# Self attention: projecting the second keys, and their activations, ahead of a group's first key scores

## The edit

In each group's turn TensorE projects the next group's second keys directly after its first keys, before the key scores of steps 0 and 1; it stood between steps 1 and 2. The rotation of `p_work` follows: `k2` is the second use of a turn, and the turned `ka` the third. ScalarE does `make_ka`, the tanh and the rescale, directly after its copy of the first keys and before the exponentials of steps 0 and 1; it stood between those of steps 5 and 6.

```diff
@@ -174,7 +174,7 @@
             q_ahead = (b, g) < (BATCH - 1, GROUPS - 2)
             ma = (b, g) > (0, 0)
             fill = PROJ_TURNS if (b, g) == (0, 0) else OUTS if g == 1 and b > 0 else X_TURNS if g == 2 and b < BATCH - 1 else []
-            return (["k"] * k_ahead + ["ka"] * ma + ["k2"] * k_ahead + ["y", "near0", "far", "near1", "near2"] * ma
+            return (["k", "k2"] * k_ahead + ["ka"] * ma + ["y", "near0", "far", "near1", "near2"] * ma
                     + fill[0:1] + ["near3"] * ma + fill[1:] + ["q"] * q_ahead)
 
         USE = {}
@@ -608,12 +608,11 @@
                         turn_max(b, g)
                         if after:
                             project(*next_, "k")
+                            project(*next_, "k2")
                         key_scores(b, g, 0)
                         key_scores(b, g, 1)
                         if some:
                             turn_ka(*prev, at)
-                        if after:
-                            project(*next_, "k2")
                         key_scores(b, g, 2)
                         key_scores(b, g, 3)
                         if some:
@@ -794,15 +793,13 @@
                             keep_q(*next_)
                             high_q(*next_, 0, 1, 2, 3)
                             keep_k(*next_)
+                            make_ka(*next_)
                         exps(0, 1)
                         if some:
                             keep_ka(*prev, at)
                         if after:
                             high_k(*next_, 0, 1, 2, 3)
-                        exps(2, 3, 4, 5)
-                        if after:
-                            make_ka(*next_)
-                        exps(6, 7)
+                        exps(2, 3, 4, 5, 6, 7)
                         if some:
                             keep_far(*prev, at)
                         exps(8, 9, 10, 11)
```

## The program it belongs to

```python
# x here is layernorm(x); heads() splits 512 into 16 heads of 32
q, k = split(x @ w_attn.T + b_attn)             # queries and first keys
v = x
y_ar = softmax(causal(q k^T / sqrt(32))) v
e  = v[1:] - y_ar[:-1]
k2 = x[:-1] @ w_k2.T + b_k2                     # second keys
qa = -leaky_relu(-q[1:] / sqrt(32), 0.02)
ka = sigmoid(k2 / sqrt(32) * 0.02)
y_ma = causal(qa ka^T) e                        # no softmax
out = (y_ar + y_ma) @ w_proj.T + 2 b_proj
```

## Where the time went without the edit

| | before |
|---|---|
| device time, median of 3 | 3208.98 us (3208.28 to 3211.84) |
| span of the profiled execution | 3220.9 us |
| its mean granted TensorE clock | 0.923 |
| TensorE busy | 2698.7 us (84%) |
| VectorE busy | 1877.6 us (58%) |
| ScalarE busy | 1228.9 us (38%) |
| GpSimd busy | 452.2 us (14%) |

### Profiler output for the unedited kernel

One profiled execution on the slowest core, in us unless ns is written; L12 is line 12 of the kernel. 1 busy time (PEld: TensorE's weight loads), 2 busy tenths in 40 slices (PEclk: granted clock), 3 DMA queues, 4 the chain that ended last, 5 costly groups with the idle time before them and its releaser, 6 DMA issues. The chain is left out here.

```text
span 3220.9 us, 42946 instructions
## 1 busy us (share of the span) xinstructions
PE 2698.7 (84%) x15280; PEld 1720.5 (53%) x15280; DVE 1877.6 (58%) x2685; ACT 1228.9 (38%) x2120; POOL 452.2 (14%) x592
## 2 busy tenths in 40 slices
PE   7785959596886959586899999899998969999999
PEld 5454536363554535354445545455454437888887
DVE  6573636465563737355767777777777734334332
ACT  4342414242342415222455554555555422222221
POOL 1131312122131313131010010100101000000000
PEclk8897979798998979797999999999999969999999
DMA  3110201111111101013111111111111131100000
GB/s 101 34 30 21 57 20 41 40 40 34 39 32 35 40 20 47 20 34 111 45 52 48 47 43 43 61 54 46 43 46 43 40 114 53 43 27 26 26 31 22
DMA packets 62486, 140.93 MB, mean 44 GB/s; under 512 B 9112, under 2 KB 10136, under 8 KB 57240
## 3 DMA queue, kind: packets, MB, share of 16 engines
q1 hardware_dynamic: 62352, 138.97, 14.2%
HBM read 71.05 MB, written 25.17 MB: 30 GB/s over the span
## 5 line engine op out<-in xcount | busy, mean ns | idle before, releaser
L1800 DVE TENSOR_REDUCE xa_negmax<-xa_p_query 128x1 f32<-128x512 f32 x512 | 343.4, 688 | 180.5 <-PE xa_p_query L1460 174.4
L1645 ACT ACTIVATE xa_prob<-xa_p_key,xa_m_scale 128x512 f32<-128x512 f32 x512 | 335.6, 686 | 205.5 <-PE xa_p_key L1446 200.1
L469 PE MATMUL sa_p_key<-sa_qs,sa_ks 97*128 97x256 f32 (+2 forms) x512 | 151.5, 388 | 284.1 <-DMA sa_qs<-sa_negmax_t 274.2
L899 DVE TENSOR_REDUCE sa_negmax<-sa_p_query 128x1 f32<-128x384 f32 (+3 forms) x384 | 227.7, 597 | 198.9 <-PE sa_p_query L488 196.8
L469 PEld LDWEIGHTS sa_p_key<-sa_qs,sa_ks 97*128 97x128 f32 x512 | 84.0, 194 | 372.8 <-issue 276.4
L1446 PE MATMUL xa_p_key<-xa_qs,xa_ks 98*128 98x512 f32 x512 | 214.8, 451 | 48.0 <-ACT xa_prob L1645 45.4
L1460 PE MATMUL xa_p_query<-xa_ks,xa_qs 97*128 97x512 f32 x512 | 228.6, 451 | 31.3 <-DVE xa_negmax L1800 27.8
L871 DVE TENSOR_TENSOR sa_ks<-sa_ka,sa_ks 32x512 fp32r<-32x512 f32 x128 | 90.5, 707 | 267.1 <-ACT sa_ks L726 265.1
L755 ACT ACTIVATE sa_prob_even<-sa_p_key 128x512 f32<-128x512 f32 x192 | 103.1, 589 | 330.3 <-PE sa_p_key L469 330.3
L487 PE MATMUL sa_p_query<-sa_ks,sa_qs 96*128 96x256 f32 (+2 forms) x512 | 216.8, 455 | 6.8 <-issue 3.1
L1460 PEld LDWEIGHTS xa_p_query<-xa_ks,xa_qs 97*128 97x128 f32 x512 | 97.4, 191 | 191.9 <-DVE xa_negmax L1800 146.1
(11 more groups left out here) (227 smaller groups left out, 5957.5 us busy)
## 6 DMA issues: line engine op xcount, KB each, us to landing
sa_rows<-in_x SPq DMA_DIRECT2D x8, 1024.0 KB, 6.4
sa_qs<-sa_qs SPq DMA_DIRECT2D x32, 256.0 KB, 3.0
sa_ks<-sa_ks SPq DMA_DIRECT2D x32, 256.0 KB, 2.9
sa_res<-in_x SPq DMA_DIRECT2D x8, 1024.0 KB, 5.4
x<-sa_res SPq DMA_DIRECT2D x32, 256.0 KB, 3.3
xa_rows<-x SPq DMA_DIRECT2D x8, 1024.0 KB, 5.6
xa_v_next<-in_ctx SPq DMA_DIRECT2D x8, 1024.0 KB, 5.3
xa_qs<-xa_qs SPq DMA_DIRECT2D x32, 256.0 KB, 2.9
```

Of the source, the lines that this page charges most:

```text
L469: mm = pe.matmul(p_key[:, n % 2, i * WIDE:i * WIDE + SEQ - start], ks[0:ROWS, slot, h, kt * P:(kt + 1) * P], qs[0:ROWS, slot, h, start:SEQ ...
L899: dve.tensor_reduce(dst, src, AX_X, ALU.max, negate=True).then_inc(s["max_made"], 1)
L1645: act.activation(prob[:, n % P_RING, :], p_key[:, n % 2, :], ACT.Exp, scale=m_scale[:, 0:1]).then_inc(s["exp_made"], 1)
L1800: dve.tensor_reduce(negmax[:, h, qt:qt + 1], p_query[:, n % 2, :], AX_X, ALU.max, negate=True)\
```

## On the chip

New time over old: 1.0264, so slower.

The changed kernel takes 3297.3 us (median of 4 runs, 3293.2 to 3308.8) against 3210.4 us (median of 4) for the kernel before in the same comparison: ratio 1.0264, 95% interval 1.0236 to 1.0293, so 87 us slower. The profiled execution spans 3295.1 us against 3220.9 us, with TensorE busy for 2748.9 us (83%) and a mean granted clock of 0.907.

A forecast was written before the change was run, and what follows sets the result against it. The prediction took ScalarE's unbroken chain to the exponentials, then GpSimd's mask, to bound an ordinary turn's first half. Ordinary turns +58 us, long-wait turns -12 us and clock +10 us gave about +56 us, 3265 us; range 3230 to 3305 us.

The forecast's parts named there:

- ScalarE's list has no slack in the first half of an ordinary turn: Ordinary turns, copy of the maxima to step 5's exponentials: anything put ahead delays mask and values; about 2.5 us per turn.
- a second projection ahead of the key scores and the tanh and rescale ahead of the exponentials share that delay: Ordinary turn: tanh waits about 1.2 us for the second projection, then tanh 0.69 us and rescale 0.63 us precede the exponentials.
- the 0.81 us which the second projection waited for ScalarE's copy pays nothing when it goes: TensorE, ordinary turn: this removed wait lay beside the chain through ScalarE, so removing it was to gain nothing.
- a lower granted clock costs some 10 us: TensorE idling more may see a lower clock for a few us in some turns; estimated at +10 us.
- the turn with the long DMA wait gains 1 to 2 us: One turn of four, 36.44 us DMA wait: second projection moves into it; 8 turns at -1.5 us, -12 us.
- the time could fall to 3168 us if ScalarE had slack behind the mask: Strongest opposite case: 8 long-wait turns give 2.82 us, 23 ordinary ones 0.81 us, 41 us in all; faster had chance 0.13.

## Afterwards

### Why the prediction was right in direction and too small in size

The kernel got 87 us slower, 3297.3 us against 3210.4 (ratio 1.0264, 1.0236 to 1.0293); 3265 us was forecast, 56 us slower, with a range of 3230 to 3305 us. The main cause: the second projection used to fill the time in which TensorE waits for ScalarE's exponentials. Ahead of the first key scores it makes these exponentials late, and the tanh and rescale ahead of them add to that. It also leaves TensorE idle while it waits for them, and behind that idle time the attention's values run at 1.2 GHz instead of 2.4. All of it falls on the 23 ordinary turns, those in which the first key scores do not wait long for the DMA of the row maxima: 3.85 us each. Filling the ordinary turns' idle time with matmuls whose result is not used brought the kernel to 3255.0 us, though their exponentials stayed as late. So about 42 of the 87 us are the clock, and the other 45 are the later exponentials. Filling the idle time in all turns brought it to 3245.6 us.

**That ScalarE's list has no slack in the first half of an ordinary turn, so that all that is put ahead of its first exponentials delays the values and the next query scores.** Right. The first exponentials came 2.55 us later (2.5 was forecast), the values 2.12 us later in a turn of group 2, since GpSimd took up 0.43 us. With the clock held up by added matmuls, turns of group 2 stayed 2.1 to 2.2 us longer than before. So the forecast's 2.5 us per turn, 58 us in 23 turns, was somewhat dear: 2.1 us are 49 us, and the 23 turns lost 41.9 us in that run.

**That a second projection ahead of the key scores and the tanh and rescale ahead of the exponentials share that delay.** Right, though in unlike parts of the whole cost. With TensorE's order alone, ScalarE's work in its old place, the kernel took 3289.9 us, 62 us more than the kernel before with only the transpose of the old y moved behind later key scores, as this order needs it (3228.0 us): about 24 us of that are the later exponentials and about 38 us the clock, since the same kernel with its idle time filled took 3252.1 us. With TensorE's order alone the values came 1.2 us later than before, against 2.1 us with the whole change; the 0.9 us between them is what the place of the tanh and rescale adds.

**That the 0.81 us which the second projection waited for ScalarE's copy pays nothing when it goes.** Borne out as far as the trace shows it: the wait is gone and the values came later all the same; no run takes it out by itself. What was not followed up is what TensorE would do there instead: these 2.8 us of work stood in its wait for ScalarE, and without them it idled for 1.13 and 2.37 us.

**That a lower granted clock costs some 10 us, for a few us in some turns.** This is the step that was mis-sized: no row stood behind the 10 us, and about 42 us were measured. In a turn of group 2, read by its lines, the 16 matmuls of the values and what is between them took 3.58 us at a granted clock of 0.50 instead of 1.85 us at 1.00, behind waits of 1.13 and 2.37 us. About 42 us in the ordinary turns came back when these waits were filled. It is a cost of every ordinary turn, not of some: the values ran slow in all 23, against 3 in the kernel before. That the forecast was only 31 us short is in part luck: this term was some 32 us too small and the gain of the turns with the long wait 11 us too large, but the delay of the exponentials was put some 13 us too high.

The Trainium skill, "TensorE: Matmul & The Clock Gate", Part 1, says that the low clock is the resting state and that activity releases it; the runs agree, for added work whose result is not used kept the clock at 1.00 in the values, and without it they ran at 0.50. The same part of the Trainium skill puts back-to-back matmuls of 512 columns at 426.7 ns from start to start at the low clock and 215.7 ns at the high one. Here they stand 0.43 us apart behind the long wait (637.15 to 637.58 us in the trace of the kernel before), which agrees, and 0.23 us apart in an ordinary turn, slightly more.

**That the turn with the long DMA wait gains 1 to 2 us.** Not in the changed kernel: its eight turns gained 0.9 us in all. The move won 2.15 us up to the values and lost 1.57 us in them to the clock; before, the low clock behind the long wait had fallen upon the second projection, which took 4.94 us there and made ScalarE wait 2.03 us for the key scores behind it. With all waits filled these turns ended 2.0 us sooner each, so the estimate fits a kernel whose clock stays up, and the 12 us that the forecast took off for them were not there. The whole loss thus comes from 23 ordinary turns at 3.85 us, where 2.5 us and a small clock term were forecast.

**That the time could fall to 3168 us if ScalarE had slack behind the mask.** It has next to none there: of the 2.55 us by which the exponentials came later, 2.12 us reached the values.

### What to carry to other kernels

Work that stands in an engine's wait for another engine can be free there, as the 2.8 us of the second projection were in an ordinary turn; before it is moved, ask what will fill the wait that it leaves, and whether its new place is ahead of a chain that is tight. On TensorE, price an opened wait twice: by the delay itself, and by the matmuls behind it at half the granted clock, read from a stretch of the trace that already runs at 0.50. Here the second was nearly as large as the first, 42 us against 45. An idle stretch filled with matmuls whose result is not used is a cheap way to part the two, as long as they do not delay the work behind them: here the values started 12.79 us after the turned maxima with them and 12.77 us without.

### What was not expected of the hardware

Short waits were enough to bring the clock down: waits of 1.13 and 2.37 us with 1.4 us of work between them left the values at 0.50, while waits of 0.81, 0.35 and 0.84 us, with a projection and other matmuls between, left it at 1.00. The lengths of the waits do not decide it alone. In the kernel before with only the transpose of the old y moved (3228.0 us), two turns with the same waits to 0.01 us (0.81, 0.78 and 0.83 us) did the values at 1.00 in the one and 0.53 in the other, 1.85 us against 3.42. With added matmuls in the long DMA wait alone (3299.5 us), 2.05 us without work ahead of the first key scores of one turn went with slow key scores (1.22 us for two), and 1.2 us in other turns with quick ones (0.72 us); but 2.79 us in the first element went with quick ones too (0.73 us), so the runs give no length of a wait from which the clock falls.

A kernel with more matmuls ran faster than one with fewer: 3245.6 us against 3297.3 us, with the mean granted clock of the profiled execution at 0.973 against 0.907.
